# Layer 1's weight matmul in two graph layers: W_agg held still for twelve rows, the product turned off TensorE

## The diff under test

In the first twelve rows of layer 1, W_agg is split into two fp32r halves and held stationary, and the row's sums, split in the same way by ScalarE and VectorE, are moved past it in three 512-column fp32r matmuls. Their product has features on the partitions; VectorE transposes its 32x32 squares into SBUF and GpSimd copies these to their places, from which ScalarE's ReLU reads. The steps that follow stand later in the tables, the buffers take one slot of the late ring, and GpSimd issues each output one row later. The other rows of layer 1 keep the four fp32 matmuls.

```diff
--- before.py
+++ after.py
@@ -20,7 +20,7 @@
 TILES = CHUNKS // TILE_CHUNKS
 TILE_COLS = TILE_CHUNKS * BLOCK
 RING = 4
-LATE_SLOTS = 8
+LATE_SLOTS = 7
 EARLY_SLOTS = 2
 HI_BUFS = 2
 LO_BUFS = 2
@@ -116,6 +116,27 @@
 }
 PE_STEPS = {0: {1: "turn"}, 1: {2: "turn"}, "moved": {}}
 
+
+WEIGHED_ROWS = range(BLOCKS, BLOCKS + 12)
+LATER_ROW = WEIGHED_ROWS[-1] + 1
+for r in WEIGHED_ROWS:
+    ends = 0 if (r - BLOCKS) % 2 == 0 else len(ROWS[r][2])
+    at = 0 if ends == 0 else 11
+    squares = 5 if ends == 0 else 14 - ends
+    x1 = 6 if ends == 0 else 22 - ends
+    relu = 14 - ends + at
+    ACT_STEPS["weighed", ends] = {3: "sums hi", relu - 1: "relu a", relu: "relu b", relu + 5: "std", relu + 6: "norm a", relu + 7: "norm b"}
+    DVE_STEPS["weighed", ends] = {2: "add", 3: "sums lo", squares: "squares", x1: "x1", relu + 1: "y", relu + 2: "stats a",
+                                  relu + 3: "stats b", relu + 4: "vare", relu + 5: "rstd"}
+    PE_STEPS["weighed", ends] = {4: "weigh"}
+
+ACT_STEPS["later"] = {8: "relu a", 9: "relu b", 17: "std", 18: "norm a", 19: "norm b"}
+DVE_STEPS["later"] = {2: "add", 6: "x1", 9: "y", 14: "stats a", 15: "stats b", 16: "vare", 17: "rstd"}
+PE_STEPS["later"] = {2: "turn"}
+ACT_STEPS["less late"] = {8: "relu a", 9: "relu b", 13: "std", 14: "norm a", 15: "norm b"}
+DVE_STEPS["less late"] = {2: "add", 8: "x1", 9: "y", 10: "stats a", 11: "stats b", 12: "vare", 13: "rstd"}
+PE_STEPS["less late"] = {2: "turn"}
+
 MOVED_ROWS = range(BLOCKS - 1)
 SQUARE = 32
 SQUARES = P // SQUARE
@@ -127,16 +148,22 @@
 def kind(r):
     if r == len(ROWS) - 2:
         return "ahead"
+    if r == LATER_ROW:
+        return "later"
+    if r == LATER_ROW + 1:
+        return "less late"
+    if r in WEIGHED_ROWS:
+        return "weighed", 0 if (r - BLOCKS) % 2 == 0 else len(ROWS[r][2])
     return "moved" if r in MOVED_ROWS else ROWS[r][0]
 
 
 def turned_before(r):
 
-    return sum(1 for q in range(r) if q not in MOVED_ROWS)
+    return sum(1 for q in range(r) if q not in MOVED_ROWS and q not in WEIGHED_ROWS)
 
 
 def moved_before(r):
-    return sum(1 for q in range(r) if q in MOVED_ROWS)
+    return sum(1 for q in range(r) if q in MOVED_ROWS or q in WEIGHED_ROWS)
 
 
 ACT_STEPS["ahead"] = {5: "relu a", 6: "relu b", 9: "std", 10: "norm a", 11: "norm b"}
@@ -172,7 +199,10 @@
         adj_hi = sb("adj_hi", [P, HI_BUFS, TILE_COLS], F32R)
         adj_lo = sb("adj_lo", [P, LO_BUFS, TILE_COLS], F32R)
 
-        with nc.sbuf_tensor("late_ring", [P, LATE_SLOTS, TILE_COLS], F32) as late_ring:
+        with nc.sbuf_tensor("late_ring", [P, LATE_SLOTS + 1, TILE_COLS], F32) as late_ring:
+            pass
+
+        with nc.sbuf_tensor("weighed", [P, LATE_SLOTS + 1, 4, BLOCK], F32R) as weighed:
             pass
         h = sb("h", [P, CHUNKS, 2, FEAT], F32R)
         h_hi, h_lo = h[:, :, 0, :], h[:, :, 1, :]
@@ -187,6 +217,8 @@
         x1_hi_flat = x1_hi[:, :, :].rearrange("p c f -> p (c f)")
         x1_lo_flat = x1_lo[:, :, :].rearrange("p c f -> p (c f)")
         agg_w = sb("agg_w", [P, FEAT])
+        agg_hi = sb("agg_hi", [P, FEAT], F32R)
+        agg_lo = sb("agg_lo", [P, FEAT], F32R)
         w_sb = sb("w_sb", [P, CHUNKS])
         ident = sb("ident", [P, FEAT])
         gate = sb("gate", [P, CHUNKS])
@@ -227,6 +259,9 @@
         acc_partial = [h_ps[:, 1, 2 * n:2 * n + 2, :, :].rearrange("p c w f -> p (c w f)") for n in range(2)]
 
         moved_v = partial_in[:, :].rearrange("p (s f) -> p s f", s=SUBS)
+        sums_hi, sums_lo = weighed[:, LATE_SLOTS, 0, :], weighed[:, LATE_SLOTS, 1, :]
+        product_squares = late_ring[:, LATE_SLOTS, 2 * BLOCK:3 * BLOCK]
+        product_v = late_ring[:, LATE_SLOTS, 3 * BLOCK:4 * BLOCK].rearrange("p (s f) -> p s f", s=SUBS)
         stage_flat = stage[:, :, :].rearrange("p s f -> p (s f)")
         part_flat = part[:, :, :].rearrange("p s f -> p (s f)")
         y_flat = [b[:, :, :].rearrange("p s f -> p (s f)") for b in y]
@@ -380,10 +420,26 @@
 
                     pool.wait_ge(part_made, BLOCKS)
                     pool.dma_start(partial_in[:, :], partials[b - FIRST_PARTIAL, :, :]).then_inc(partial_loaded, 16)
-                if i:
-                    before = LAYER1_ROWS[i - 1]
-                    pool.wait_ge(out_made, i)
+                r = BLOCKS + i - 1
+                if r in WEIGHED_ROWS:
+
+                    pool.wait_ge(squares_made, moved_before(r + 1))
+                    pool.wait_ge(part_made, r)
+                    squares = product_squares.rearrange("p (s n) -> p s n", s=SUBS)
+                    for feats in range(SQUARES):
+                        fr = slice(feats * SQUARE, (feats + 1) * SQUARE)
+                        for some in range(SQUARES):
+                            nr = slice(some * SQUARE, (some + 1) * SQUARE)
+                            done = nc.gpsimd.tensor_copy(product_v[nr, :, fr], squares[fr, :, nr])
+                    done.then_inc(squares_moved, 1)
+
+                if i >= 2:
+                    before = LAYER1_ROWS[i - 2]
+                    pool.wait_ge(out_made, i - 1)
                     pool.dma_start(out[:, before * SUBS:(before + 1) * SUBS, :], stage[:, :, :]).then_inc(out_done, 16)
+            before = LAYER1_ROWS[BLOCKS - 2]
+            pool.wait_ge(out_made, BLOCKS - 1)
+            pool.dma_start(out[:, before * SUBS:(before + 1) * SUBS, :], stage[:, :, :]).then_inc(out_done, 16)
             pool.wait_ge(out_done, 16 * (BLOCKS - 1))
 
         @block.scalar
@@ -417,6 +473,12 @@
                     if r - 1 in MOVED_ROWS:
                         act.wait_ge(squares_moved, moved_before(r))
                     nc.scalar.copy(sumT[:, :], acc[r % 2][:, :]).then_inc(sum_copied, 1)
+                elif step == "sums hi":
+                    act.wait_ge(sum_added, i + 1)
+
+                    if i:
+                        act.wait_ge(product_made, i)
+                    nc.scalar.copy(sums_hi, sumT[:, :]).then_inc(sums_hi_made, 1)
                 elif step == "partial" and shared(b):
                     act.wait_ge(tile_used, ROW_END[r])
                     if b > FIRST_PARTIAL:
@@ -432,10 +494,14 @@
                                                     scale=inv_deg[:, s:s + 1])
                     done.then_inc(part_made, 1)
                 elif step in ("relu a", "relu b"):
-                    act.wait_ge(turned_made, turned_before(r + 1))
+                    if r in WEIGHED_ROWS:
+                        act.wait_ge(squares_moved, moved_before(r + 1))
+                    else:
+                        act.wait_ge(turned_made, turned_before(r + 1))
                     act.wait_ge(y_made, r)
+                    sums = product_v if r in WEIGHED_ROWS else turned_v
                     for s in (0, 1) if step == "relu a" else (2, 3):
-                        done = nc.scalar.activation(part[:, s, :], turned_v[:, s, :], ACT.Relu,
+                        done = nc.scalar.activation(part[:, s, :], sums[:, s, :], ACT.Relu,
                                                     scale=gate[:, b * SUBS + s:b * SUBS + s + 1])
                     if step == "relu b":
                         done.then_inc(part_made, 1)
@@ -486,6 +552,9 @@
                         project_hi(p)
                     if p == ROW_END[0] + 6:
                         nc.scalar.preload_act_table(ACT.Sqrt)
+                    if p == ROW_END[7]:
+                        act.wait_ge(agg_w_in, 16)
+                        nc.scalar.copy(agg_hi[:, :], agg_w[:, :]).then_inc(agg_hi_made, 1)
                     if p >= HI_BUFS:
 
                         act.wait_ge(hi_used, p - HI_BUFS + 1)
@@ -549,6 +618,8 @@
                 nc.vector.tensor_tensor(gate[:, :], gate[:, :], keep[:, :], ALU.mult).then_inc(gate_scaled, 1)
                 nc.vector.scalar_tensor_tensor(out=eps_kept[:, :], in0=keep[:, :], scalar=EPS, in1=keep[:, :],
                                                op0=ALU.mult, op1=ALU.mult)
+                dve.wait_ge(agg_hi_made, 1)
+                nc.vector.tensor_tensor(agg_lo[:, :], agg_w[:, :], agg_hi[:, :].bitcast(F32), ALU.subtract).then_inc(agg_lo_made, 1)
 
             def input_lo(t):
                 dve.wait_ge(x_hi_made, t + 1)
@@ -565,7 +636,16 @@
                 layer, b, _ = ROWS[r]
                 i = r - BLOCKS
                 nodes = slice(b * SUBS, (b + 1) * SUBS)
-                if step == "squares":
+                if step == "squares" and layer:
+                    dve.wait_ge(product_made, i + 1)
+
+                    if i:
+                        dve.wait_ge(squares_moved, moved_before(r))
+                    nc.vector.transpose(product_squares, turned[:, :]).then_inc(squares_made, 1)
+                elif step == "sums lo":
+                    dve.wait_ge(sums_hi_made, i + 1)
+                    nc.vector.tensor_tensor(sums_lo, sumT[:, :], sums_hi.bitcast(F32), ALU.subtract).then_inc(sums_lo_made, 1)
+                elif step == "squares":
```

(28 more changed lines are left out.)

## What the kernel has to compute

```python
def _L0_gnn_ref(features, adj, neigh_W, lin_W):
    h = features @ neigh_W.T
    deg = adj.sum(axis=1, keepdims=True) + 1.0
    h = adj @ h / deg
    return concatenate([features, h], axis=-1) @ lin_W.T

def _L1_gnn_ref(X, A_hat, w, W_agg):
    agg = relu((A_hat @ X) @ W_agg)
    s = sigmoid(w)[:, None]
    return s * agg + (1.0 - s) * X

x = layernorm(x + _L0_gnn_ref(x, adj, neigh_W, lin_W))
out = layernorm(x + _L1_gnn_ref(x, adj, w, W_agg))
```

## The kernel as it stood

| | before |
|---|---|
| median of 3 runs | 1447.66 us (1447.59 to 1448.15) |
| the profiled execution | 1448.48 us, span 1446.6 us |
| TensorE matmul (PE) busy | 1437.8 us, 99% |
| VectorE (DVE) busy | 1068.6 us, 74% |
| ScalarE (ACT) busy | 897.6 us, 62% |
| GpSimd (POOL) busy | 285.3 us, 20% |
| chain that ended last | PE 98%, DMA 1% |
| granted TensorE clock, mean | 0.999 |

### Profiler output for the unedited kernel

The page is one execution under the profiler, slowest core; times in us unless marked ns, Lnnn a source line. Parts: engine busy times, 40 slices in busy tenths (PEclk is TensorE's granted clock), DMA queues, the critical chain, the costliest instruction groups (busy, mean ns, idle before and its releaser), DMA issues.

```text
span 1446.6 us, 16622 instructions
## 1 busy us (share of the span) xinstructions
PE 1437.8 (99%) x6496; PEld 1196.4 (83%) x6496; DVE 1068.6 (74%) x780; ACT 897.6 (62%) x722; POOL 285.3 (20%) x293
## 2 busy tenths in 40 slices
PE   9999999999999999999999999999999999999998
PEld 8888888888888888888888888888888888888887
DVE  6889878768667566564646464447998998999898
ACT  7777667656546454453535444337777877877776
POOL 0055325505405042231403030100000000000000
PEclk9999999999999999999999999999999999999999
DMA  9899999879778486766655666578999999999990
GB/s 356 330 385 401 357 364 362 301 287 366 258 286 323 170 309 228 271 246 229 262 209 222 221 239 233 189 302 361 423 409 391 391 378 414 381 392 397 397 374 31
DMA packets 66590, 450.18 MB, mean 311 GB/s; under 512 B 7824, under 2 KB 8464, under 8 KB 14032
## 3 DMA queue, kind: packets, MB, share of 16 engines
q1 hardware_dynamic: 62640, 437.61, 78.5%
q0 software_dynamic: 3440, 11.27, 2.0%
q10 hardware_dynamic: 432, 0.23, 0.1%
HBM read 441.22 MB, written 7.86 MB: 310 GB/s over the span
## 4 chain that ended last, share of the span: by engine, by line
PE 98%; DMA 1%; DVE 0%; ACT 0%; issue 0%; SPq 0%; DVEq 0%; ACTq 0%
PE acc L846 26%; PE acc L840 25%; PE acc L839 25%; PE h_ps L840 6%; PE h_ps L846 6%; PE h_ps L839 6%; PE h_ps L747 1%; PE turned L764 1%; DMA ring<-adj_tiles 1%; PE acc L784 0%; DVE adj_lo L672 0%; ACT adj_hi L498 0%; PE h_ps L831 0%; PE acc L792 0%; ACT adj_hi L467 0%
## 5 line engine op out<-in xcount | busy, mean ns | idle before, releaser
L672 DVE TENSOR_TENSOR adj_lo<-ring,adj_hi 128x2048 fp32r<-128x2048 f32 x246 | 563.4, 2291 | 271.3 <-ACT adj_hi L498 268.6
L498 ACT CAST adj_hi<-ring 128x2048 fp32r<-128x2048 f32 x246 | 471.0, 1915 | 366.6 <-PE h_ps L840 256.2
L840 PE MATMUL acc<-adj_hi,h 128*128 128x512 f32 x1012 | 394.4, 390 | 0.0
L839 PE MATMUL acc<-adj_hi,h 128*128 128x512 f32 x1012 | 394.2, 390 | 0.0
L369 POOL COPY partial_in<-sumT 32x128 f32<-32x128 f32 x240 | 261.5, 1089 | 666.1 <-DVE sumT L575 656.7
L672 DVE TENSOR_TENSOR adj_lo<-late_ring,adj_hi 128x2048 fp32r<-128x2048 f32 x108 | 247.2, 2289 | 32.8 <-ACT adj_hi L498 31.5
L846 PE MATMUL acc<-adj_lo,h 128*128 128x512 f32 x1012 | 270.7, 390 | 0.2 <-DVE adj_lo L672 0.2
L498 ACT CAST adj_hi<-late_ring 128x2048 fp32r<-128x2048 f32 x108 | 206.9, 1915 | 71.0 <-PE acc L840 64.3
L839 PE MATMUL acc<-adj_hi,x_hi 128*128 128x512 f32 x624 | 244.4, 392 | 0.0
L840 PE MATMUL acc<-adj_hi,x_lo 128*128 128x512 f32 x624 | 243.2, 390 | 0.0
L846 PEld LDWEIGHTS acc<-adj_lo,h 128*128 128x128 f32 x1012 | 189.9, 188 | 40.0 <-DVE adj_lo L672 0.6
(11 more groups left out here) (99 smaller groups left out, 687.4 us busy)
## 6 DMA issues: line engine op xcount, KB each, us to landing
ring<-adj_tiles SPq DMA_DIRECT2D x246, 1024.0 KB, 5.7
late_ring<-adj_tiles SPq DMA_DIRECT2D x108, 1024.0 KB, 7.4
x_cols<-adj_tiles SPq DMA_DIRECT2D x56, 1024.0 KB, 5.0
x_cols<-xT SPq DMA_DIRECT2D x16, 256.0 KB, 8.6
out<-stage POOLq DMA_DIRECT2D x15, 256.0 KB, 6.6
partials<-stage POOLq DMA_DIRECT2D x14, 256.0 KB, 6.2
partial_in<-partials POOLq DMA_DIRECT2D x14, 256.0 KB, 6.7
ring<-adj_tiles SPq DMA_DIRECT2D x6, 512.0 KB, 9.3
```

The source lines that it names most:

```text
L498: nc.scalar.copy(adj_hi[:, p % HI_BUFS, :], raw(slot)).then_inc(hi_made, 1)
L672: nc.vector.tensor_tensor(adj_lo[:, p % LO_BUFS, :], raw(PLACES[p][0]), adj_hi[:, p % HI_BUFS, :].bitcast(F32), ALU.subtract).then_inc(lo_ ...
L839: nc.tensor.matmul(bank_[:, :], feat_hi[:, chunk + k, :], hi, start=(first and k == 0), stop=False)
L840: done = nc.tensor.matmul(bank_[:, :], feat_lo[:, chunk + k, :], hi, start=False, stop=False)
```

## Timing with the edit

The kernel now needs 0.66% more time.

| | before | after |
|---|---|---|
| median | 1447.62 us (1447.51 to 1448.15, 6 runs) | 1457.26 us (1456.65 to 1457.41, 6 runs) |
| ratio, 95% interval | | 1.0066 (1.0055 to 1.0076) |
| span of the profiled execution | 1446.6 us | 1455.4 us |

The changed kernel is 9.6 us slower. Of one kernel among the experiments (the last) the traced execution was disturbed (6530 us in place of some 1450), and its trace is not read.

What follows compares the result with a forecast made beforehand. TensorE, busy all 40 us of a 40 us window in layer 1, was taken to set the time. 1447.7 - 2.7 (matmuls saved) + 0.4 (short waits) = 1445.4 us, range 1444.0 to 1452.0.

Steps and rivals of the forecast that it cites:

- The saving at TensorE: Layer 1's twelve changed rows: three new matmuls cost 0.68 us against 0.91, saving 0.23 us a row, 2.7 us in all.
- A few tenths of a us in all for short waits: Layer 1: VectorE's and ScalarE's added pieces fit mostly in the slack; short TensorE waits add 0.4 us.
- The copies: Layer 1: sixteen GpSimd copies stretched to 25 us delay ScalarE's ReLU, TensorE about 1.5 us in six rows; 1455 us.
- The lost slot of the late ring: Late ring loses one slot; loads are issued as slots fall free and no cast waited, so given nothing.

Runs made afterwards that it cites:

- the last: Changed kernel with rows 7 and 9's ReLU in one step, row 11's sum y one step earlier, rows 8 and 10's ReLU one tile later: 1449.76 us.

## Afterwards

### Why the prediction was wrong

The forecast was 1445.4 us, a little faster; the kernel took 1457.26 us against 1447.62.

**The main cause.** In the changed kernel ScalarE, which must cast every tile before TensorE can use it, stands still three times at a row's ReLU, and each time TensorE stalls by 2.5 to 3 us: 8.5 us of TensorE's time in all. Twice (rows 8 and 10 of layer 1, counted from 0) it waits for GpSimd's sixteen copies of the turned product, once (row 12, the first with the old turn) for VectorE's sum of the row before. With half of the copies left out the kernel took 1451.64 us, 5.6 us less; with that sum one tile earlier, 1455.02 us, 2.2 us less. With the sum earlier, the ReLU of rows 7 and 9 done in one step, and the ReLU of rows 8 and 10 moved by one tile, it took 1449.76 us with the whole computation done: 7.5 of the 9.6 us are a matter of a few entries in the step tables.

**The saving at TensorE: right.** The prediction held that three 512-column fp32r matmuls take 0.68 us where four fp32 matmuls took 0.91. Blocks of adj_lo matmuls stand 3.40 us apart with the new product between them, 3.63 with the old, 2.72 with none. Twelve rows make 2.7 us, and they are in the trace.

**"A few tenths of a us in all for short waits": this step failed.** The prediction allowed 0.4 us for the waits of TensorE that the new work on the other engines would bring, and the stalls came to 12.3 us: 8.46 in the three long ones, the rest in sixteen short ones. It added VectorE's new work to its mean share (0.88 and some 0.05 more) and read room from that. The mean is no guide where engines work in strict order with two buffers between them: one operation that waits, or two extra ones behind the same tile, are paid at once when the lead over TensorE is used up. The short stalls come mostly from VectorE's added pieces. In a kernel with row 11's sum earlier and the ReLU of rows 7 and 9 in one step, leaving out VectorE's new subtraction alone took them from 4.1 to 1.6 us and the time from 1454.30 to 1451.44 us; with half of GpSimd's copies left out of the changed kernel they only fell from 3.9 to 3.2 us. What the new transpose costs was not tested by itself.

**The copies: a risk named, its size misread.** The prediction named the ReLU that waits for GpSimd as the strongest way to a slower kernel, at 1455 us, and left it out of its range (to 1452.0), since copies that took 19.2 and 21.9 us in layer 0 seemed to fit in nine tiles, or 24.5 us, less ScalarE's lead; it saw harm only at 25 us. But the distance was not nine tiles: the first half of the ReLU stands eight tiles behind the squares (VectorE's transpose), and from the end of the squares to the moment at which ScalarE is ready the trace has 20.6 us at row 8. Copies of 20.0 to 20.6 us, as they took in the six rows with these steps, just fit in that if they start at once, which they did in rows 0, 2, 4 and 6. In rows 8 and 10 the buffer was still read by the row before, they started 2.8 and 3.0 us late, and they ended too late. Started at once they took 22.5 and 22.2 us in these two rows, because more of VectorE's long operations then lay beside them, and still ended 1.81 and 1.95 us too late. So it was not six rows with 1.5 us each but two with 3 us, and that the forecast of this risk, 1455 us, lies near the measured time is partly luck: 2.5 us of the long stalls and the 3.9 us of short ones have other causes.

**One more wait that the prediction did not see.** The ReLU of row 12 overwrites a buffer that row 11's sum must have read, and the tables put both behind the same tile. VectorE finishes its part of a tile later than ScalarE, so ScalarE waited 3.09 us and TensorE stalled by 2.5. That the two steps collide can be read from the tables alone.

**The lost slot of the late ring, put at nothing: right as far as the trace shows.** No cast in layer 1 waited for a load. A kernel before with one slot less was not run.

**What stays open.** With the three long stalls mended the kernel is still 2.2 us slower than before (0.7 to 3.6 by the 95% interval). The trace of the kernel with row 11's sum earlier and the ReLU of rows 7 and 9 in one step has -2.7 us at the matmuls and about +4.1 us of short stalls, which would make 1.4. This lies inside the interval, so whether another 0.8 us are lost somewhere is not shown. Nor is it shown which of the short waits between ScalarE and VectorE make the 1.6 us of short stalls that are left without the subtraction.

**What carries to other kernels.** Where an engine executes in strict order, look for the waits in it that are ended by a slower engine, and work out each from its own row's steps (when does the other engine finish, when does this one arrive), not from shares of busy time. A transfer of work from a full engine to three others saves the difference on the full one (here 0.23 us of 0.91), and every wait that the new hand-overs bring has to be smaller than that. A step that must follow another engine's step belongs at least one tile behind it when the other engine handles the tile later: row 11's sum one tile earlier was worth 2.2 us here.

**What the runs showed of the hardware that was not expected.** A 32x128 copy of GpSimd took 0.29 us beside a VectorE operation with one input in PSUM, and 2.3 us beside the 2.28 us subtraction that reads two inputs from SBUF: it ended 0.15 us behind that subtraction. Beginning the same sixteen copies 2.8 us earlier let them end only 0.5 us earlier, both counted from the end of the transpose in front of them (22.45 us in place of 20.19). The Trainium skill, "SBUF — State Buffer", section "Who interferes with whom", says that a VectorE instruction with two SBUF inputs contends with a GpSimd instruction that reads SBUF, that the port pair which they share is an exclusive lock, with the order of issue deciding who is blocked, and that a VectorE instruction with at most one SBUF input, outside the 2-port modes, does not contend; by that rule these copies cannot pass a subtraction that is already running, and the trace agrees, with 2.3 us beside the one kind and 0.29 us beside the other. VectorE pays as well: in the changed kernel's layer 1 its 128x512 sum y took 0.775 us on average the ten times that copies ran beside it, and 0.680 us the three times that none did.
